# A neighbour-quantile kernel: two pairs of blocks in place of three, and a last block of two tiles sorted with features on partitions

## The edit

The blocks become four of three tiles in two pairs, three of four tiles that are sorted alone, and a last one of two tiles. In the last block every row has two neighbouring places of one row each (`twin_code`); each place gathers four of the eight neighbours, the four gathered slots are transposed, and the network runs with features on partitions and 64 rows along the free dimension. Its aggregate needs no transpose. The searches for long rows stand between its steps. `count_mid` takes two products instead of fifteen, with a running sum on VectorE. Where several instructions are waited for together, the earlier ones no longer signal. `WARM` products ahead of the last part are 12 instead of 16.

```diff
-BLOCKS = ((0, 3), (3, 6), (6, 9), (9, 12), (12, 15), (15, 18), (18, 22), (22, 26))
+BLOCKS = ((0, 3), (3, 6), (6, 9), (9, 12), (12, 16), (16, 20), (20, 24), (24, 26))
 NB = len(BLOCKS)
-PAIRS = 3
+PAIRS = 2
 ALONE = 2 * PAIRS
 LAST = NB - 1
+SINGLES = LAST - ALONE
...
-WARM = 16
+WARM = 12
 WIDE = 4
-COUNT_AFTER = (5, 6, 11, 12, 17, 21, 22)
-COUNT_AMID = (16, 24)
+COUNT_AFTER = (5, 6, 11, 12, 15, 16, 19, 20, 23, 24)
...
+        xagg = late[:, 4:6, :].rearrange("p k s -> p (k s)").rearrange("p (s c) -> p s c", c=2)
...
+        alone_slots = (gath_s[0], gath_s[1], gath_b[0])
+        gath_x = gath_a
+        xa = quads_a[:].rearrange("p q k d -> p (q k d)")[:, 512:1024].rearrange("p (q k d) -> p q k d", q=2, k=4)
+        xb = quads_b[:].rearrange("p q k d -> p (q k d)")[:, 0:512].rearrange("p (q k d) -> p q k d", q=2, k=4)
+        xs = merged[:].rearrange("p k d -> p (k d)")[:, 0:12 * HALF].rearrange("p (k d) -> p k d", k=12)
+        xo = order[:].rearrange("p k d -> p (k d)")[:, 0:5 * HALF].rearrange("p (k d) -> p k d", k=5)
...
+            numbers(twin_code[:], [[1, HALF], [0, 2]], -OUT_OF_CLASS, 0)
+            numbers(own_twin[:], [[2, HALF]], 0, -1)
...
             for j in range(PAIRS):
                 gather_pair(j)
-            gather_alone(0)
-            gather_alone(1)
+            for i in range(SINGLES):
+                gather_alone(i)
+            pool.wait_ge(s_idx_x, 1)
+            pool.wait_ge(s_xpads, 1)
+            for k in range(4):
+                gather(gath_x, idx_x, k, s_gath_x)
...
+            def write_last_pads():
+                act.wait_ge(s_agg_a, PAIRS)
+                for k in range(4):
+                    last = nc.scalar.activation(gath_x[:, k, :], pads[:, k % 2, :], ACT.Copy, scale=part_f[:, 1:2])
+                last.then_inc(s_xpads, 1)
...
             act.wait_ge(s_sq, 22)
             find_spots(2)
             find_spots(3)
-            find_spots(4)
-            find_spots(5)
-            find_spots(6)
             comb_copy(1)
             out_copy(0)
             out_copy(1)
+            find_spots(4)
             comb_copy(2)
+            find_spots(5)
             out_copy(2)
             comb_copy(3)
-            find_spots(7)
             out_copy(3)
+            find_spots(6)
             comb_copy(4)
             out_copy(4)
+            find_spots(7)
             comb_copy(5)
             out_copy(5)
+            act.wait_ge(s_xturned, 1)
+            nc.scalar.activation(x_odd, pairs_x[:, :, :, 1], ACT.Copy).then_inc(s_xodd, 1)
...
-            act.wait_ge(s_combps, NB)
-            nc.scalar.activation(comb[LAST % 2][:, 0:P], ps_comb[:, 0:P], ACT.Copy).then_inc(s_comb, 1)
             act.wait_ge(s_yps, 1)
             nc.scalar.activation(y_sb[:], ps_y, ACT.Copy).then_inc(s_y, 1)
-            for h in range(2):
-                act.wait_ge(s_outps, LAST + 1 + h)
-                act.wait_ge(s_out[LAST - 2], 16)
-                nc.scalar.activation(res[LAST % 2][:, 2 * h:2 * h + 2, :],
-                                     ps_out[1 - h][:, 0:2 * D].rearrange("p (t d) -> p t d", d=D),
-                                     ACT.Copy).then_inc(s_res, 1)
+            out_copy(LAST)
...
-                    if amid and s == 1:
-                        count_places(t + 1)
                 last.then_inc(s_w, 1)
             def count_mid():
-                pe.wait_ge(s_ismid, PAIRS + 2)
-                for b in range(NB):
-                    last = nc.tensor.matmul(ps_mid[:, b:b + 1], before[:], is_mid[:, b:b + 1], start=(b == 0),
-                                            stop=True, skip_group_check=True)
-                    if b < NB - 1:
-                        last = nc.tensor.matmul(ps_mid[:, b + 1:NB], ones_bf[:],
-                                                is_mid[:, b:b + 1].broadcast_to([P, NB - 1 - b]), start=False,
-                                                stop=False, skip_group_check=True)
-                last.then_inc(s_mplace, 1)
+                pe.wait_ge(s_midsum, 1)
+                nc.tensor.matmul(ps_mid, before[:], is_mid[:], start=True, stop=False, skip_group_check=True)
+                nc.tensor.matmul(ps_mid[:, 1:NB], ones_bf[:], mid_sum[:, 0:NB - 1], start=False, stop=True,
+                                 skip_group_check=True).then_inc(s_mplace, 1)
...
+            def turn_last():
+                pe.wait_ge(s_gath_x, 4 * 16)
+                for k in range(4):
+                    last = nc.tensor.transpose(ps_x[:, k * P:(k + 1) * P], gath_x[:, k, :], ident[:])
+                last.then_inc(s_xturned, 1)
...
             def listed_part_last():
-                pe.wait_ge(s_agg_s, 2)
-                pe.wait_ge(s_comb, LAST)
-                nc.tensor.transpose(ps_comb[:, 0:P], agg[:, LAST, :], ident[:]).then_inc(s_combps, 1)
-                pe.wait_ge(s_comb, NB)
-                nc.tensor.matmul(ps_y, comb[LAST % 2][:, 0:P], w_pool[:], start=True, stop=True).then_inc(s_yps, 1)
+                pe.wait_ge(s_xagg, 1)
+                nc.tensor.matmul(ps_y, xagg[:].rearrange("p s c -> p (s c)"), w_pool[:], start=True,
+                                 stop=True).then_inc(s_yps, 1)
                 pe.wait_ge(s_spots_late, LAST - 1)
                 pe.wait_ge(s_y, 1)
-                for t in range(WIDE):
-                    last = nc.tensor.matmul(last_bank(t), late_spots[:, 3, t * P:(t + 1) * P], y_sb[:], start=False,
-                                            stop=True, skip_group_check=True)
-                    if t % 2:
-                        last.then_inc(s_outps, 1)
+                for t in range(2):
+                    last = nc.tensor.matmul(ps_out[LAST % 2][:, t * D:(t + 1) * D],
+                                            late_spots[:, 3, t * P:(t + 1) * P], y_sb[:], start=False, stop=True,
+                                            skip_group_check=True)
+                last.then_inc(s_outps, 1)
...
-                for t in range(WIDE):
-                    nc.tensor.matmul(last_bank(t), mspots[:, t * P:(t + 1) * P], my[:], start=False, stop=False,
-                                     skip_group_check=True)
+                for t in range(2):
+                    nc.tensor.matmul(ps_out[LAST % 2][:, t * D:(t + 1) * D], mspots[:, t * P:(t + 1) * P], my[:],
+                                     start=False, stop=False, skip_group_check=True)
...
             for t in range(NT):
-                if t + 1 < NT and t not in COUNT_AFTER + COUNT_AMID:
+                if t + 1 < NT and t not in COUNT_AFTER:
                     count_places(t + 1)
                 if t == BLOCKS[block_of(t)][0]:
                     number_words(block_of(t))
-                fill_words(t, t in COUNT_AMID)
-                if t == 17:
+                fill_words(t)
+                if t == 16:
...
             turn(1)
             own_part(0)
             listed_part(0)
-            count_mid()
             own_part(1)
             listed_part(1)
+            count_mid()
             turn(2)
             own_part(2)
             collect_mid()
+            pe.wait_ge(s_xdiag, 1)
+            nc.tensor.matmul(ps_xbound, ones_f[:], xdiag[:].rearrange("p a s -> p (a s)"), start=True,
+                             stop=True).then_inc(s_xwide, 1)
             listed_part(2)
             turn(3)
             own_part(3)
             listed_part(3)
+            turn(4)
             own_part(4)
-            turn(4)
             listed_part(4)
             own_part(5)
-            turn(5)
             pe.wait_ge(s_mkeys, 1)
             nc.tensor.matmul(ps_mkeys, spread[:], mkeys[:], start=True, stop=True).then_inc(s_mspread, 1)
-            listed_part(5)
-            own_part(6)
+            turn(5)
             pe.wait_ge(s_mdiag, 1)
             nc.tensor.matmul(ps_mn, ones_f[0:MID, :], mdiag[:].rearrange("p a m -> p (a m)"), start=True,
                              stop=True).then_inc(s_mwide, 1)
-            turn(6)
-            listed_part(6)
-            own_part_last()
-            pe.wait_ge(s_slsum, 1)
-            nc.tensor.matmul(ps_slow, ones_f[:], slow_sum[:], start=True, stop=False)
-            nc.tensor.matmul(ps_slow, ones_f[0:MID, :], mbad[:], start=False, stop=True).then_inc(s_slps, 1)
+            listed_part(5)
+            turn_last()
...
+            turn(6)
+            own_part(LAST)
+            listed_part(6)
             pe.wait_ge(s_sln, 1)
             n_slow = pe.value_load(slow_n[0:1, 0:1], min_val=0, max_val=N)
             for _ in range(WARM):
-                nc.tensor.matmul(ps_w[1][1][:, 0:HW], ones_bf[:], sq_ring[0][:, 0:HW], start=True, stop=True)
+                nc.tensor.matmul(ps_comb[:, 0:HW], ones_bf[:], sq_ring[0][:, 0:HW], start=True, stop=True)
...
+                v.tensor_scalar(parity[:, 0:1], part_f[:, 1:2], 0.0, None, ALU.is_equal)
+                v.tensor_scalar(parity[:, 1:2], part_f[:, 1:2], -1.0, None, ALU.add)
```

(169 more changed lines are left out.)

146 lines of the change are left out of this document (64 added, 82 removed).

## What the kernel has to compute

```python
mask = A != 0
rank = jnp.cumsum(mask.astype(jnp.int32), axis=1) - 1
num_nbr = mask.sum(axis=1)
skip = jnp.where(num_nbr > 5, jnp.ceil(num_nbr / 2).astype(jnp.int32), jnp.int32(1))
keep = mask & ~(mask & ((rank + 1) % skip[:, None] == 0))
n_keep = keep.sum(axis=1)
vals = jnp.where(keep[:, :, None], x[None, :, :], big)
svals = jnp.sort(vals, axis=1)
for q in (0.25, 0.5, 0.75):
    idx = jnp.maximum(jnp.ceil(q * n_keep).astype(jnp.int32) - 1, 0)
    agg = agg + w_q * jnp.take_along_axis(svals, idx[:, None, None], axis=1)[:, 0, :]
agg = jnp.where((n_keep > 0)[:, None], agg, 0)
out = (0.5 * agg + 0.5 * x) @ W.T + b + x
```

## Where the time went without the edit

| what | before |
|---|---|
| median of 3 runs | 164.81 us (164.23 to 164.96) |
| profiled execution, its own time | 164.5 us |
| its span | 162.7 us |
| mean granted TensorE clock | 0.792 |
| PE busy | 96.2 us, 59% |
| DVE busy | 108.2 us, 67% |
| ACT busy | 99.7 us, 61% |
| POOL busy | 72.4 us, 45% |
| DMA, mean over the span | 307 GB/s |

### One profiled run, no edit

One profiled execution on the slowest core, in us unless ns is written; L12 is line 12 of the kernel. 1 busy time (PEld: TensorE's weight loads), 2 busy tenths in 40 slices (PEclk: granted clock), 3 DMA queues, 4 the chain that ended last, 5 costly groups with the idle time before them and its releaser, 6 DMA issues.

```text
span 162.7 us, 1990 instructions
## 1 busy us (share of the span) xinstructions
PE 96.2 (59%) x491; PEld 49.2 (30%) x492; DVE 108.2 (67%) x491; ACT 99.7 (61%) x93; POOL 72.4 (45%) x104
## 2 busy tenths in 40 slices
PE   0002928965193496017996069717399997765960
PEld 0000303422131142002242024302146884643450
DVE  1013284739752468899875866889879999998910
ACT  3077777777866777766766876677796363431021
POOL 7990000000577720287750078771774288460030
PEclk9999985795569959855559755985559999998696
DMA  5999999999999999999999999999710243302002
GB/s 173 426 425 425 435 432 429 422 421 429 425 410 407 398 402 418 421 423 402 416 400 407 435 416 397 403 411 388 302 54 12 75 120 93 86 7 67 2 4 71
DMA packets 9571, 49.99 MB, mean 307 GB/s; under 512 B 1715, under 2 KB 5307, under 8 KB 6230
## 3 DMA queue, kind: packets, MB, share of 16 engines
q1 hardware_dynamic: 7648, 47.71, 72.4%
q0 software_dynamic: 1760, 2.07, 4.3%
q10 hardware_dynamic: 150, 0.07, 0.1%
HBM read 49.61 MB, written 1.71 MB: 315 GB/s over the span
## 4 chain that ended last, share of the span: by engine, by line
DVE 39%; DMA 31%; PE 19%; issue 6%; ACT 1%; SPq 1%; DVEq 0%
DMA adj<-in_adj 31%; PE ps_w L607 12%; DVE hot L856 5%; DVE rec L867 3%; PE ps_w L769 3%; DVE merged L970 2%; DVE merged L968 2%; DVE quads_b L968 2%; DVE quads_b L970 2%; DVE rest L908 1%; PE ps_w L597 1%; DVE keys L912 1%; DVE order L1015 1%; DVE quads_a L970 1%; DVE top L891 1%
## 5 line engine op out<-in xcount | busy, mean ns | idle before, releaser
L483 ACT ACTIVATE sq<-adj 128x3328 bf16<-128x3328 int32 x26 | 77.4, 2977 | 33.5 <-DMA adj<-in_adj 33.5
L607 PE MATMUL ps_w<-sq,hot 128*128 128x416 bf16 x208 | 59.4, 448 | 3.0 <-DVE hot L856 3.0
L428 POOL DMA_INDIRECT gath_a<-in_table,idx_a x12 | 13.7, 1144 | 51.5 <-DVEq L928 48.8
L584 PE MATMUL ps_place<-classes,before 128*128 128x2 bf16 x26 | 4.8, 184 | 53.1 <-DVEq L845 52.8
L607 PEld LDWEIGHTS ps_w<-sq,hot 128*128 128x128 bf16 x208 | 21.0, 119 | 27.8 <-issue 17.5
L856 DVE SCALAR_TENSOR_TENSOR hot<-slot_code,ps_place,strip_unit 128x256 bf16<-128x256 f32 (+1 forms) x44 | 22.0, 535 | 9.5 <-PE ps_place L584 4.4
L428 POOL DMA_INDIRECT gath_b<-in_table,idx_b x24 | 25.0, 1042 | 7.3 <-issue 7.3
L428 POOL DMA_INDIRECT gath_s<-in_table,idx_s x16 | 18.9, 1179 | 12.2 <-DVE idx_s L916 7.9
L584 PEld LDWEIGHTS ps_place<-classes,before 128*128 128x128 bf16 x26 | 2.9, 111 | 62.6 <-DVEq L845 50.8
L841 DVE TENSOR_SCALAR classes<-meta 128x1 bf16<-128x1 bf16 x18 | 2.8, 155 | 26.5 <-ACT sq L483 25.9
L867 DVE MAX8 rec<-ps_w 128x8 f32<-128x208 f32 x32 | 9.7, 367 | 0.0
(11 more groups left out here) (243 smaller groups left out, 160.0 us busy)
## 6 DMA issues: line engine op xcount, KB each, us to landing
adj<-in_adj SPq DMA_DIRECT2D x26, 1664.0 KB, 12.7
out<-res SPq DMA_DIRECT2D x6, 192.0 KB, 2.1
xT<-in_xT SPq DMA_DIRECT2D x1, 896.0 KB, 17.4
xT<-in_xT SPq DMA_DIRECT2D x1, 768.0 KB, 15.3
gath_b<-in_table,idx_b POOLq DMA_INDIRECT x24, 6.1
gath_s<-in_table,idx_s POOLq DMA_INDIRECT x16, 2.8
out<-res SPq DMA_DIRECT2D x1, 256.0 KB, 2.3
out<-res SPq DMA_DIRECT2D x2, 128.0 KB, 2.6
```

The source lines that it names most:

```text
L428: nc.gpsimd.indirect_dma_start(slots[:, k, :], None, x_table, bass.IndirectOffsetOnAxis(ap=indices[:, k:k + 1], axis=0), bounds_check=TABL ...
L483: nc.scalar.activation(sq_ring[t % RING][:], adj_ring[t % RING][:], ACT.Square, accum_out=meta[:, t, 0:1]).then_inc(s_sq, 1)
L584: last = nc.tensor.matmul(ps_class[:, t, :], before[:], classes[:, t, :], start=(t == first), stop=True, skip_group_check=True)
L607: last = nc.tensor.matmul(ps_w[b % 2][h][:, 0:HW], hot[t % 3][:, s, :], sq_ring[t % RING][:, first:first + HW], start=False, stop=end and ...
```

## A guess before measuring

The adjacency stream was taken to set the pace up to the last tile and VectorE behind it; +4.0 us to the last aggregate, -1.8 us behind it and -0.5 us before gave +1.7 us: 166.5 us, range 163.8 to 168.3 us.

## On the chip

The edit cost 2.0% of the run time.

The change makes the kernel slower. The median went from 164.74 us (163.72 to 165.04, 10 runs) to 167.68 us (167.02 to 168.52, 10 runs). The ratio of the times is 1.0195, with a 95% interval of 1.0165 to 1.0224. The profiled execution after has a span of 166.2 us, against 162.7 us.

What follows compares the result with a forecast made beforehand.

Steps and rivals of the forecast that it cites:

- VectorE bounds the whole part behind the last tile: Once tile 25 has its places, VectorE runs almost without a gap until the last aggregate; TensorE, ScalarE and the store follow.
- the part up to the last words: Stretch until the last words are listed: expected about 0.5 us earlier than at 124.7 us, no more.
- The last aggregate was said to come 4.0 us later: VectorE's grown list behind the last words was to delay the last aggregate about 4.0 us from 155.1 us.
- network, bounds and pick: Last block on features: about 4 us for its own network of about 17 operations, 1 us more for bounds and pick.
- fewer signals save little: The 32 searches stay at 2.5 us, since signalled searches already follow each other every 0.08 us.
- the part behind the last aggregate gets 1.8 us shorter: From the last aggregate on, dropped transpose and halved products were to save about 1.8 us in all.
- The two terms of this step: Behind the last aggregate: transpose and its copy go, 0.6 us; two groups of eight products are halved, saving 1.1 us.
- the 1.7 us of the sum: Net change forecast for the whole kernel: +4.0 - 1.8 - 0.5 = +1.7 us.
- From there the end is shorter: Step from the last aggregate to the program's end, claimed to be about 1.8 us shorter.
- The way to the other side: Moved work frees VectorE around tiles 22 to 25; last words listed 3 us earlier instead of 0.5 us, time 164.0 us.

## Looking back

### Why the prediction was right in its direction and its range, and where it failed

The main cause of the measured outcome is VectorE's work behind the last tile. The last block's own network, 14 compare operations of 3.7 us in all, stands ahead of both things that can end the program: the last aggregate, from which the last store follows, and the sum of the long rows, from which a scatter and GpSimd's drain follow. In the timelines 4.18 us of added time lie between the arrival of the collected long rows and the last aggregate (23.48 us before, 27.66 us after), and the network is 3.7 us of them. With its compare steps left out the ratio to the kernel before fell from 1.0165 to 1.0046 (four warming products in both), and with the scatter of the long rows left out as well from 1.0092 to 0.9916, 2.9 us. With the full change the second end became the later one: the scatter started 3.44 us later, at 159.52 us, GpSimd's drain ended 3.95 us later, 1.7 us behind that of SyncE, and the profiled execution ended 3.46 us later. The forecast was 166.5 us, 1.7 us above before, with a range of 163.8 to 168.3 us. Measured were 167.68 us, 2.9 us above before. The path of the last store did move by the 1.7 us of the forecast (seen landed at 162.22 and 163.92 us), but the program ended on another one. No term stood for that; the range held the outcome by its width.

- That VectorE bounds the whole part behind the last tile was right before the change, and after it only from 131 us on, where it was busy 10.66 of 11 us up to 142 us and 15.45 of the 16 us that follow. From 121 to 131 us it was busy 7.77 of 10 us and waited twice for TensorE, 0.91 us for the last words and 0.78 us for the collected long rows. Its total busy time rose by 4.4 us.
- That the part up to the last words would hardly move, by 0.5 us, was about right. Tile 25's places started 0.6 us earlier, and the last words were being listed from 124.36 us, against 124.62 us in the timeline of before, 0.26 us earlier.
- The last aggregate was said to come 4.0 us later, but the sum took the 0.5 us of the earlier words off again, so it stands for 3.5 us. It came 3.42 us later, at 158.26 us. The network was put at 4 us and took 3.7 us, with the searches standing in the waits between its layers. In part this agreement is luck. A pick of 1.9 us went away between the last words and the long rows, and some 0.5 us of listing was added, yet that stretch got only 0.50 us shorter (6.74 to 6.24 us), since VectorE then waited for TensorE. Behind it 4.18 us were added, where network, bounds and pick had been put at 5 us.
- That fewer signals save little was right. The 32 signalled searches of before took 2.54 us, and twelve after the change, with one signal for all, 1.01 us. Less the 0.16 us of the last one, that is 0.077 us from one start to the next in both. By the Trainium skill, "VectorE: DVE Perf Modes", section "The DRAIN you can't avoid", eight copies take as long with a semaphore behind each as with one behind the last. The trace agrees for these searches, with 0.077 us either way.
- That the part behind the last aggregate gets 1.8 us shorter was nearly right for the path of the last store: from the end of the last aggregate to the end of the last copy it went from 4.34 us to 2.77 us, by 1.57 us. (The two terms of this step, 0.6 and 1.1 us, add up to 1.7 us.) The copy of the last result moved by 1.85 us, close to the 1.7 us of the sum. With the scatters of both kernels left out the change cost 1.3 us (1.0092 / 1.0012).
- The step that failed is "From there the end is shorter", where the store was taken for the only end. The sum of the long rows has its own way out: a product, a copy, a scatter by GpSimd, and GpSimd's drain, which took 5.68 us before and 6.19 us after. Before, that drain ended at 162.01 us and SyncE's at 162.52 us, so the path had 0.5 us of room and was in no row that was read. With the searches woven between the network's layers the sum started at 157.54 us instead of 152.79 us. Sixteen warming products had held TensorE until 154.46 us before, so 3.44 us of this arrived at the scatter, and none of the shortening of the last products touches it. GpSimd's drain ended 1.7 us behind SyncE's. Leaving the scatter out gave 1.7 us back in the kernel after (1.0195 to 1.0092) and nothing in the kernel before (1.0012). Putting the searches ahead of the network again, with four warming products, took the ratio from 1.0195 to 1.0078 (by all runs, from 1.018 to 1.013, as half of them stayed at 167.3 us and more), while four warming products alone gave 1.0165, no difference that can be told.
- The way to the other side, words listed 3 us earlier, did not come, for two reasons that the traces show. VectorE lagged the stream less, 1.3 us from the end of the last square to tile 25's places instead of 3.1 us. But the last square itself started at 116.13 us instead of 114.99 us; and behind the places VectorE had to wait 0.91 us for TensorE to fill the last words. In the five runs built on the changed kernel the last square started at 115.92 to 116.25 us, and in the one built on the kernel before at 115.19 us. What makes the stream about 1 us longer was not tried.

What stays open is why the kernels with the searches first, or without the network, spread over 3 us from run to run. One late execution of the kernel without the network had the granted clock at 0.50 from 149.3 to 156.1 us, which held the store of block 6 and with it the scatter. The changed kernel without its scatter had the same fall in its profiled execution (0.50 from 149.6 to 156.4 us), and block 6's store was issued at 156.06 us instead of 153.94 us; there the last store set the end, and the ten times spread over 0.8 us. This fits a clock that makes the runs late by way of block 6's store and GpSimd's wait for it. That it explains every late run was not shown.

### What to carry to other kernels

List every way on which a kernel ends, each engine's last instruction and its drain among them, and see by how much each one trails the last; a path with 0.5 us of room is the bound as soon as its input moves by more. Work that is put between the steps of a chain to fill its waits delays its own consumer by the whole chain, so the result with the longest way behind it should be made first.

### What the runs showed of the hardware

- GpSimd's drain at the end took 5.68 to 6.19 us behind a scatter, and 4.55 us in the three kernels without one. It was 5.68 to 5.70 us in four of the five profiled executions with a scatter and 6.19 us in the kernel after; why is open. It is in no busy row. SyncE's took 0.01 us.
- With 4 warming products and the searches first TensorE was busy 0.63 us between 154 and 158 us, and the granted clock was 0.50, its lower level of 1.2 GHz, from 158.2 us; the last four products took 1.19 us in place of 0.68 us. With 4 and nothing else changed it was 0.50 from 158.6 us, with 12 it stayed at 1.00 until 162.5 us.
- The last store, 128 KB, was seen landed 1.8 us after its issue with the searches first (160.75 to 162.58 us), and 2.6 us in the kernel after (161.35 to 163.92 us). In the kernel after without its scatter it took 2.5 us as well, and with four warming products and the scatter in place 1.9 us, so the scatter is not what slowed it; the cause stays open.
